# Graph layer with residual norm on eight cores: weighted sums of the second half in array quarters, softmax tile by tile, norms shared with GpSimd

**Profiler page.** One profiled execution on the slowest core, in us unless ns is written; L12 is line 12 of the kernel. 1 busy time (PEld: TensorE's weight loads), 2 busy tenths in 40 slices (PEclk: granted clock), 3 DMA queues, 4 the chain that ended last, 5 costly groups with the idle time before them and its releaser, 6 DMA issues.

```text
span 65.1 us, 1342 instructions; the slowest of 8 cores (63.7 to 65.1 us)
## 1 busy us (share of the span) xinstructions
PE 57.4 (88%) x484; PEld 53.2 (82%) x484; DVE 41.4 (64%) x126; ACT 32.8 (50%) x70; POOL 26.6 (41%) x37
## 2 busy tenths in 40 slices
PE   3999659989999999999999999999999999998000
PEld 3999449789998888898889899999999999997000
DVE  1041259999998810029269509955799999699930
ACT  0561127346089932740654389033983679878100
POOL 5526033657049997900009997000002786011000
PEclk9999999999999999999999999999999999999965
DMA  0898799999899987100000000000000030461552
GB/s 0 218 258 167 220 316 280 329 359 325 285 364 339 187 158 320 57 0 5 0 10 0 5 0 10 0 0 0 0 0 0 0 121 0 150 211 47 201 194 73
DMA packets 4535, 8.48 MB, mean 130 GB/s; under 512 B 621, under 2 KB 3502, under 8 KB 4526
## 3 DMA queue, kind: packets, MB, share of 16 engines
q1 hardware_dynamic: 4016, 7.83, 40.1%
q10 hardware_dynamic: 510, 0.53, 2.7%
HBM read 6.79 MB, written 1.57 MB: 128 GB/s over the span
## 4 chain that ended last, share of the span: by engine, by line
PE 72%; DMA 11%; DVE 9%; issue 1%; ACTq 1%; DVEq 0%
DMA w1e_emb_sb<-in_w1e_emb_dram 11%; PE row_ps L938 10%; PE row_ps L940 10%; PE row_ps L939 10%; PE front_ps L1043 5%; PE front_ps L1056 4%; PE row_ps L959 4%; PE front_ps L940 3%; PE row_ps L963 3%; PE row_ps L968 3%; PE front_ps L939 3%; PE front_ps L938 3%; DVE stats L793 2%; PE front_ps L1072 2%; DVE res L788 2%; DVE normed L825 1%
## 5 line engine op out<-in xcount | busy, mean ns | idle before, releaser
L381 POOL TENSOR_TENSOR xb<-xb,wo_b_sb 128x384 f32<-128x384 f32 x8 | 8.0, 1046 | 6.9 <-DVE attn L665 6.6
L395 POOL TENSOR_TENSOR rstd<-var_eps,minus_half 128x1 f32<-128x1 f32 x4 | 2.3, 572 | 10.2 <-DVE var_eps L762 10.2
L429 ACT ACTIVATE y_sb<-row_ps 128x386 f32<-128x386 f32 x8 | 3.6, 491 | 4.8 <-PE row_ps L940 4.8
L945 PE MATMUL front_ps<-ones 128*128 128x128 f32 x20 | 4.1, 394 | 1.0 <-DVE ones L568 1.0
L373 POOL TENSOR_TENSOR xT_lo<-xT_sb,xT_hi 128x512 fp32r<-128x512 f32 x3 | 3.8, 1298 | 2.9 <-ACT xT_hi L443 2.9
L719 DVE TENSOR_TENSOR h_lo<-h_sb,h_hi 128x512 fp32r<-128x512 f32 x6 | 4.8, 809 | 0.3
L938 PE MATMUL row_ps<-wo_hi,h_hi 128*128 128x384 f32 (+1 forms) x15 | 4.9, 328 | 0.0
L939 PE MATMUL row_ps<-wo_lo,h_hi 128*128 128x384 f32 (+1 forms) x15 | 4.9, 324 | 0.0
L940 PE MATMUL row_ps<-wo_hi,h_lo 128*128 128x384 f32 (+1 forms) x15 | 4.9, 324 | 0.0
L364 POOL TENSOR_TENSOR w2T_lo<-w2T_sb,w2T_hi 128x384 fp32r<-128x384 f32 (+1 forms) x2 | 2.6, 1299 | 5.3 <-DVE w2T_hi L575 5.3
L945 PEld LDWEIGHTS front_ps<-ones 128*128 128x128 f32 x20 | 3.9, 303 | 1.0 <-DVE ones L568 1.0
(11 more groups left out here) (152 smaller groups left out, 172.4 us busy)
## 6 DMA issues: line engine op xcount, KB each, us to landing
xb<-in_xn_dram SPq DMA_DIRECT2D x2, 768.0 KB, 14.5
out_dram<-normed SPq DMA_DIRECT2D x7, 192.0 KB, 2.3
xT_sb<-in_xT_dram SPq DMA_DIRECT2D x3, 256.0 KB, 8.0
xT_sb<-in_xT_dram SPq DMA_DIRECT2D x1, 768.0 KB, 10.6
w1T_sb<-in_w21T_dram SPq DMA_DIRECT2D x3, 192.0 KB, 5.0
gcn_sb<-in_gcn_w_dram SPq DMA_DIRECT2D x3, 192.0 KB, 7.8
normed<-in_w2n_dram SPq DMA_DIRECT2D x1, 576.0 KB, 8.6
wo_sb<-in_wo_w_dram SPq DMA_DIRECT2D x1, 576.0 KB, 12.3
```

Source lines behind the costliest of these rows:

```text
L381: nc.gpsimd.tensor_tensor(xb[g][:, t, :], xb[g][:, t, :], wo_b_sb[:], ALU.add).then_inc(xb_ready, 1)
L429: nc.scalar.activation(y_sb[g][:, t, :], row_ps[:, t, 0:YW], ACT.Identity).then_inc(y_ready, 1)
L945: nc.tensor.matmul(col_ps[:, 0, 0:P], ones[:], ones[:], start=True, stop=True)
```

**Old kernel.**

| | before |
|---|---|
| median of 3 runs | 66.81 us (66.14 to 66.89) |
| profiled execution | 66.91 us |
| its span, slowest core (core 3) | 65.1 us (cores 63.7 to 65.1) |
| granted TensorE clock, core 3 | 0.980 |
| busy: PE, DVE, ACT, POOL | 57.4, 41.4, 32.8, 26.6 us |

**Reference program.**

```python
# x (128, 64, 384) float32, adj (128, 64, 64) int32 with values 0 and 1; HID = DS = 384, DEP = 64
dep_emb = dep_emb_table[adj]
hi_t = (h @ W1_w[:HID])[:, :, None, :] + dep_emb @ W1_w[HID:] + W1_b
hj_t = (h @ W2_w[:HID])[:, None, :, :] + dep_emb @ W2_w[HID:] + W2_b
relevance = jnp.sum(hi_t * hj_t, axis=-1)
A = softmax(jnp.where(adj != 0, relevance, -1e9), axis=2)
h_syn = relu((A @ h) @ gcn_w + gcn_b)
x = layernorm(x + h_syn @ Wo_w + Wo_b)      # eps 1e-5
```

**Modification.**

- The second half's weighted sums are 64x64 products in array quarters, as the first half's. Their third chunk, and the second half's output tiles 0 and 1, go to other banks of PSUM (h_ps, last_out_ps).
- The second half's softmax is masked, exponentiated and divided for tiles 0 and 1, then 2, then 3. Tile 3's row term is read from PSUM.
- On ScalarE the first norm stands ahead of the copy of attnT. The first half's norm of tile 3 and the second half's of tile 1 are GpSimd's, and GpSimd adds epsilon to the variance. Two residual tiles, not one, have their sums accumulated.
- VectorE does the first half's residual and statistics tile by tile, with tile 3's behind the split of h.
- On TensorE the first output tiles wait for y tiles 0 and 1 of the second half to be copied. The last output tile is cut: five of its nine products stand ahead of the weighted sums, four behind.
- In the front, the low parts of w2 chunk 1, the high part of x chunk 0 and the casts of one column change engines.

```diff
-        first_h_ps = (front_ps[:, 0:2, 0:TOK // 2], front_ps[:, 2:4, 0:TOK // 2], row_ps[:, 2:4, 0:TOK // 2])
+        h_ps = [(front_ps[:, 0:2, 0:TOK // 2], front_ps[:, 2:4, 0:TOK // 2], row_ps[:, r:r + 2, 0:TOK // 2])
+                for r in (2, 0)]
+        last_out_ps = (front_ps[:, 2, 0:HID], front_ps[:, 3, 0:HID], row_ps[:, 2, 0:HID])
...
-            for e in range(KC - 1):
-                pool.wait_ge(w2_hi_ready, e + 1)
-                nc.gpsimd.tensor_tensor(w2T_lo[:, e, 0:width(e)], w2T_sb[:, e, 0:width(e)],
-                                        w2T_hi[:, e, 0:width(e)].bitcast(F32), ALU.subtract).then_inc(w2_lo_ready, 1)
+            pool.wait_ge(w2_hi_ready, 1)
+            nc.gpsimd.tensor_tensor(w2T_lo[:, 0, 0:HID], w2T_sb[:, 0, 0:HID], w2T_hi[:, 0, 0:HID].bitcast(F32),
+                                    ALU.subtract).then_inc(first_w2_lo_ready, 1)
...
+            def pool_norm(g, t):
+                nc.gpsimd.tensor_scalar(normed[g][:, t, :], res[:, t, :], mean_var[:, t, 0:1], rstd[:, t:t + 1],
+                                        ALU.subtract, ALU.mult).then_inc(pool_norm_done, 1)
             for n in range(TILES):
+                pool.wait_ge(aggr_ready, n + 1)
+                nc.gpsimd.tensor_scalar(var_eps[:, n:n + 1], mean_var[:, n, 1:2], LN_EPS, None,
+                                        ALU.add).then_inc(var_ready, 1)
                 pool.wait_ge(var_ready, n + 1)
                 nc.gpsimd.tensor_tensor(rstd[:, n:n + 1], var_eps[:, n:n + 1], minus_half[:, n:n + 1],
                                         ALU.pow).then_inc(rstd_ready, 1)
                 pool.wait_ge(rstd_ready, n + 1)
-                nc.gpsimd.tensor_scalar(shift[:, n:n + 1], mean_var[:, n, 0:1], rstd[:, n:n + 1], -1.0, ALU.mult,
-                                        ALU.mult).then_inc(shift_ready, 1)
-            for n in range(TILES, ACT_NORMS):
-                t = n % TILES
-                pool.wait_ge(last_rstd_ready, n - TILES + 1)
-                nc.gpsimd.tensor_scalar(shift[:, t:t + 1], mean_var[:, t, 0:1], rstd[:, t:t + 1], -1.0, ALU.mult,
-                                        ALU.mult).then_inc(last_shift_ready, 1)
+                if n < TILES - 1:
+                    nc.gpsimd.tensor_scalar(shift[:, n:n + 1], mean_var[:, n, 0:1], rstd[:, n:n + 1], -1.0, ALU.mult,
+                                            ALU.mult).then_inc(shift_ready, 1)
+                else:
+                    pool_norm(0, n)
+            pool.wait_ge(last_rstd_ready, 1)
+            nc.gpsimd.tensor_scalar(shift[:, 0:1], mean_var[:, 0, 0:1], rstd[:, 0:1], -1.0, ALU.mult,
+                                    ALU.mult).then_inc(last_shift_ready, 1)
+            pool.wait_ge(last_rstd_ready, 2)
+            pool_norm(GROUPS - 1, 1)
...
-            act.wait_ge(x0_in[0], 16)
-            nc.scalar.activation(xT_hi[0][:, 0, :], xT_sb[0][:, 0, :], ACT.Identity).then_inc(x_hi_ready[0], 1)
+            columns = (slice(0, 1), slice(1, KC))
             for k in range(KC):
                 act.wait_ge(gcn_in[k], 16)
                 nc.scalar.activation(gcn_hi[:, k, 0:HID], gcn_sb[:, k, :], ACT.Identity).then_inc(gcn_hi_ready, 1)
+                if k == 0:
+                    for c in columns:
+                        act.wait_ge(m_ps_done, c.stop)
+                        nc.scalar.activation(gcn_hi[:, c, HID:HID + 1], m_ps[:, c, HID:HID + 1],
+                                             ACT.Identity).then_inc(row_hi_ready, 1)
...
-                        nc.scalar.activation(h_sb[:, c, :].rearrange("p (t b n) -> p b t n", b=2, n=NODES),
-                                             first_h_ps[c].rearrange("p b (t n) -> p b t n", n=NODES), ACT.Relu,
-                                             bias=gcn_b_sb[:, c:c + 1]).then_inc(relu_done, 1)
-                    else:
-                        nc.scalar.activation(h_sb[:, c, :], col_ps[:, c, :], ACT.Relu,
-                                             bias=gcn_b_sb[:, c:c + 1]).then_inc(relu_done, 1)
+                    nc.scalar.activation(h_sb[:, c, :].rearrange("p (t b n) -> p b t n", b=2, n=NODES),
+                                         h_ps[g][c].rearrange("p b (t n) -> p b t n", n=NODES), ACT.Relu,
+                                         bias=gcn_b_sb[:, c:c + 1]).then_inc(relu_done, 1)
                 act.wait_ge(relu_done, KC * (g + 1))
...
             y_tile(1, 2)
+            exp_part(1, range(TILES - 1))
+            act.wait_ge(row_ready, 4)
             y_tile(1, 3)
-            exp_part(1)
+            exp_part(1, (TILES - 1,))
             act.wait_ge(act_warmed, 1)
             nc.scalar.activation(act_warm[:], ones[:, 0:1], ACT.Sqrt).then_inc(act_warmed, 1)
+            norm_tile(0)
             attnT_part(1)
-            norm_tile(0)
             relu_part(1)
-            for n in range(1, TILES):
+            for n in range(1, TILES - 1):
                 norm_tile(n)
-            summed_deviation(TILES)
-            for n in range(TILES + 1, ACT_NORMS):
-                deviation(n)
-            for n in range(TILES, ACT_NORMS):
-                norm_tile(n)
-            for n in range(ACT_NORMS, GROUPS * TILES):
+            for n in range(TILES, TILES + SUMMED):
+                summed_deviation(n)
+            norm_tile(TILES)
+            for n in range(TILES + SUMMED, GROUPS * TILES):
                 deviation(n)
...
+            for e in range(1, KC):
+                w2_high(e)
+                w2_low(e)
+            w1_low(KC - 1)
...
+            x0_high(0)
             x0_low(0)
...
-            def attn_part(g):
-                dve.wait_ge(exp_done, TILES * (g + 1))
-                nc.vector.reciprocal(exp_inv[:], exp_sum[:]).then_inc(inv_ready, 1)
-                dve.wait_ge(inv_ready, g + 1)
-                if g >= 1:
+            def attn_part(part, exps, tiles):
+                dve.wait_ge(exp_done, exps)
+                nc.vector.reciprocal(exp_inv[:, tiles], exp_sum[:, tiles]).then_inc(inv_ready, 1)
+                dve.wait_ge(inv_ready, part)
+                if part >= 2:
                     dve.wait_ge(first_attnT_ready, 2 * (NODES // SQUARE) ** 2)
                 for b in range(2):
                     r = slice(b * NODES, (b + 1) * NODES)
-                    nc.vector.tensor_tensor(attn[r, :, r], expd[r],
-                                            exp_inv[r].rearrange("p (t o) -> p t o", o=1).to_broadcast([NODES, TILES, NODES]),
+                    nc.vector.tensor_tensor(attn[r, tiles, r], expd[r, tiles, :],
+                                            exp_inv[r, tiles].rearrange("p (t o) -> p t o", o=1).to_broadcast(
+                                                [NODES, tiles.stop - tiles.start, NODES]),
                                             ALU.mult).then_inc(attn_ready, 1)
...
+            def mask_tiles(tiles, row_column):
+                nc.vector.tensor_scalar(row_term[:, tiles], row_column, c1c2[:, 0:1], None, ALU.add).then_inc(row_ready, 1)
+                dve.wait_ge(row_ready, 1 + max(tiles.stop - 1, 1))
+                for t in range(tiles.start, tiles.stop):
                     nc.vector.scalar_tensor_tensor(out=masked[:, t, :], in0=adj_sb[:, 1, t, :], scalar=row_term[:, t:t + 1],
                                                    in1=row_mask[:, t, :], op0=ALU.mult, op1=ALU.add).then_inc(masked_ready, 1)
-                    if t % 2 == 1:
-                        max_part(t + 2, slice(t - 1, t + 1))
+                max_part(1 + tiles.stop, tiles)
...
+            dve.wait_ge(y_ready, TILES + 2)
+            mask_tiles(slice(0, 2), y_sb[1][:, 0:2, HID:HID + 1].rearrange("p t o -> p (t o)"))
+            dve.wait_ge(y_ready, TILES + 3)
+            mask_tiles(slice(2, 3), y_sb[1][:, 2, HID:HID + 1])
...
             def layer_norm(n):
-                if n >= 1:
-                    residual(n)
-                    aggregate(n - 1)
+                residual(n)
                 tile_stats(n)
-                if n >= 1:
-                    variance(n - 1)
-            residual(0)
-            attn_part(1)
+                aggregate(n)
+            dve.wait_ge(y_done, 2 * TILES)
+            mask_tiles(slice(3, 4), row_ps[:, 3, HID:HID + 1])
+            attn_part(2, 2 * TILES - 1, slice(0, TILES - 1))
             layer_norm(0)
-            for n in range(1, TILES):
-                layer_norm(n)
-            aggregate(TILES - 1)
-            variance(TILES - 1)
+            attn_part(3, 2 * TILES, slice(TILES - 1, TILES))
+            layer_norm(1)
+            layer_norm(2)
             h_split(1)
+            layer_norm(3)
...
-            summed_residual(TILES)
-            for n in range(TILES + 1, GROUPS * TILES - 1):
-                later_residual(n)
-                if n > TILES + 1:
-                    variance(n - 1)
-                later_stats(n)
-                if n == TILES + 1:
-                    variance(TILES)
```

(143 more changed lines are left out.)

38 lines of the change are left out of this document (15 added, 23 removed).

**Predicted.** From 37 us on TensorE was taken to set the pace, VectorE close behind. The last residual 0.5 to 0.6 us earlier, with norm and stores unchanged, gave 66.81 - 0.6 = 66.2 us, range 65.4 to 66.9.

**Outcome.** Change in run time: +1.9%.

| | before | after |
|---|---|---|
| median | 66.86 us (66.14 to 67.55, 10 runs) | 68.54 us (67.71 to 69.97, 10 runs) |
| ratio | | 1.0194, 95% interval 1.0140 to 1.0249 |
| profiled execution | 66.91 us | 68.57 us |
| span: slowest core, median of eight | 65.1, 64.7 us | 66.7, 66.0 us |
| TensorE's last product ends, median of eight | 59.6 us | 59.0 us |

The kernel became 1.9% slower. The forecast was 66.2 us, in a range of 65.4 to 66.9. In this pair of executions all the compute ends half a microsecond earlier, as forecast, but only 0.14 us of that lies in the stretch that the change was to shorten; TensorE had come to that stretch 0.4 us earlier. Then the stores take 1.9 us longer. I call the time from VectorE's last norm to the end of the span the tail.

A forecast was written before the change was run, and what follows sets the result against it.

The forecast's parts named there:

- The array quarters: Second half's weighted sums on TensorE: in quarters they take 1.56 us like the first half's, not 2.59, saving 1.03 us.
- The wait for attnT: TensorE before the second half's weighted sums: attnT comes near 50.3 us, wanted near 49.8, so about half a microsecond idle.
- The end of the compute: End of the kernel: TensorE ends some 0.5 us earlier, VectorE's last residual 0.5 to 0.6 us earlier.
- the front 0.1 us either way: Start of the kernel: the moves there only shift slack, worth 0.1 us either way.
- the norm and the stores behind it unchanged: Behind VectorE's last residual: the last norm and the output stores take as long as before, adding nothing.
- off the path: Tail of the kernel: the norms given to GpSimd do not lengthen the path to the end.
- The strongest way to the other side: Later attnT idles TensorE beyond the 1.03 us gained, and VectorE, slowed beside GpSimd's norms, ends the tail later: 67.4 us.

**Why the prediction was wrong.**

**The array quarters: right.** The forecast took the second half's weighted sums from 2.59 to 1.56 us by the first half's rows; they took 1.56.

**The wait for attnT: right.** It set attnT near 50.3 us and about half a microsecond of idle TensorE; attnT was there at 50.1 and TensorE waited 0.49 us.

**The end of the compute: right by luck.** Forecast was that TensorE would end 0.5 us earlier, as 1.03 us saved less half a microsecond of waiting, and VectorE's last residual 0.5 to 0.6. TensorE's last product did end 0.56 us earlier in the median of eight cores, and VectorE's last norm 0.54. But from the first half's weighted sums to its last product, the whole stretch on which the change was to act, TensorE took 22.62 us before and 22.48 after, which is 0.14 us less. From the transposes to the next half's output tiles 4.60 us became 4.34, a saving of 0.26 and not 0.5, and 0.09 more came behind them; the change of shape and the cut tile may have cost the rest, which no run separates. And ahead of the transposes 0.21 us was lost, a wait that the forecast did not have: in the slowest core they start 0.40 us behind the last product ahead of them, where it was 0.17 before, just after VectorE ends the last part of the softmax at 48.01 us. The other 0.42 us was there when the first half's sums began, at 36.95 us before and 36.53 after. The forecast gave the front 0.1 us either way, and the two executions do not show that the change made more of it: that start differs by 1.1 us among the cores of one execution, and its median over eight cores was 36.7 to 37.1 in five other traces with the front of before and 36.4 to 37.1 in four with the changed one.

**The step that failed: "the norm and the stores behind it unchanged", with GpSimd's norms "off the path".** The store path grew by 1.9 us: from VectorE's last norm to the end of the span (the tail) it was 2.6 us before and 4.5 after (medians of eight cores). I had priced GpSimd's norm by whether compute waits for it, which nothing does, and had not asked when it ends, when its store goes out, or what else the DMA engines carry then. GpSimd takes 1.67 us for a norm that ScalarE makes in 0.70, and VectorE gives it the reciprocal only between tile 3's halves, at 59.35 us, though the deviation was there at 58.4. So the norm ends at 61.3 us, where ScalarE's ended at 59.8 before, and the tile's store, issued at 59.86 before, is issued at 61.31. The strongest way to the other side that I named (attnT still later, VectorE slowed) did not happen either.

**The main cause.** Two things move to the end together, and together they cost what neither costs alone: the 192 KB store of the second half's tile 1 joins the last burst, and GpSimd starts its last instruction 0.9 us later than before (median of eight cores) while the last norm comes 0.5 us earlier, so that the 8 KB instruction fetch that follows its end falls into the burst as well. In the kernel before, a late GpSimd end alone made a ratio of 1.0019 (0.9980 to 1.0058), the held store alone 1.0057 (1.0017 to 1.0097), and both together 1.0261 (1.0174 to 1.0349). Three of eight cores then had a tail of 4.4 to 4.7 us and five of 3.1 to 3.8. The late GpSimd norm alone, put into the kernel before, took the median core (the median over the spans of all eight cores in all executions) from 64.6 to 65.9 us and the tail to 3.9; its ratio, 1.0415 (1.0169 to 1.0661), also holds a core whose compute ended 2 us late. With both taken away from the changed kernel, its time was 66.1 and 66.5 us, its median core 64.05 us against 64.2 of the kernel before: the loss is gone and a small gain shows, for which I have no interval, about as large as the 0.14 us of TensorE's stretch and far from the 0.6 forecast. Norming on ScalarE alone, with the late reciprocal kept, left most of the loss (median core 66.2 us against 64.6, tail 3.9), so the lateness counts more than the engine. Issuing that store behind the others did not help (66.6, tail 4.8), so it is not the order either. What is open is the median tail: 3.5 us with the two put into the kernel before, 4.5 in the changed kernel.

**How the two meet** is read from the traces, not shown by a run of its own. Two 8 KB instruction fetches stand near the end of every core. The first moves with GpSimd: with nothing but one tiny late GpSimd instruction added to the kernel before, it came 2.0 to 2.1 us behind that instruction in all eight cores. The second follows VectorE's last norm by 1.4 to 2.2 us in all 88 cores of the eleven traces, those of the kernel before and of the changed one included. In the slowest core after, the first came at 61.72 us and took 0.65 us. The second came at 63.74, nearly all store packets were done by 64.1, the fetch held a DMA engine for 1.1 us up to 64.84, and then the last store packets went one by one until 65.84. In the slowest core before, the second fetch began, at 64.10, only as the stores were through. This divides all 88 cores: in 36 of them nine or more store packets ended only after the second fetch had, and their tails are 3.8 to 5.4 us; in the other 52 at most one did, and their tails are 2.2 to 3.2. The cores of one execution divide in the same way where the loss was in only some of them. So the likely reading is that the late store and the first fetch keep one DMA engine behind the others until the second fetch comes, and that what is left on it then waits for that fetch too. That would also be why one late fetch alone does no harm. No run moved the second fetch, so this step stays an inference.

The page "DMA: Bandwidth & Descriptors" of the Trainium skill, in its section on queues, rings and completion order, has each DMA engine take turns between the queues that it has work for, a whole packet of one queue at a time. The lone packets behind the fetch agree with that, but the profile does not name the engine, so that they share one stays an inference. The page "Runtime: NRT & Kernel Launch" of the Trainium skill, section on instruction fetch mechanics, says that a taken branch out of the fetched window forces a DMA fetch of its target. GpSimd's program does end in a branch past a part that is not run, and the first fetch follows its last instruction's start by 1.8 to 2.3 us in all sixteen cores of the two kernels (by 1.4 to 1.8 in the changed kernel with both taken away); which engine's code is fetched, no view says.

**What to carry to other kernels.**

Work that no compute waits for still has a deadline if a store depends on it: write down when each output tile's store is issued, and keep the last burst as small as it was. When an engine is given the last piece of work, look also at what its program's end sets off, since instruction fetches use the same DMA engines as the stores. And when two suspects each cost next to nothing alone, try them together too: costs of 0.2% and 0.6% made 2.6%. Check a saving over the stretch in which it was to arise: the end of the compute, 0.56 us earlier, seemed to confirm a forecast of 0.5, but the stretch itself was only 0.14 us shorter.

**What was not expected of the hardware.**

- An instruction fetch of 8 KB took between 0.3 and 2.2 us of a DMA engine among the stores at the end; in the kernel after, the last store packets came 0.8 to 1.8 us behind the bulk of them, in the kernel before 0.1 to 0.4 us.
- SyncE's issue of a 192 KB store, 0.33 us as a rule, took 0.43 to 1.01 us in the last burst after the change, for the store of tile 2 (before, 0.33 to 0.90).
- The tail is not graded but stepped: with the same program some cores end 2.5 us behind their last norm and others 3.8 to 4.3 (the changed kernel with one store left out). In all 88 cores traced it was 2.2 to 3.2 us or 3.8 to 5.4, by whether store packets were left when an instruction fetch ended. So a change can leave the median core alone and still move the time.
- GpSimd's two-operation tensor_scalar on 128x384 float32 took 1.66 to 1.69 us, ScalarE's activation of the same tile 0.70.
